# A gated convolution layer, two group norms and a 3x3 convolution: stage 2 as five products on resident tiles, fed per strip

**Profile.** The page is one execution under the profiler, slowest core; times in us unless marked ns, Lnnn a source line. Parts: engine busy times, 40 slices in busy tenths (PEclk is TensorE's granted clock), DMA queues, the critical chain, the costliest instruction groups (busy, mean ns, idle before and its releaser), DMA issues.

```text
span 1003.7 us, 9883 instructions; the slowest of 8 cores (979.0 to 1003.7 us)
## 1 busy us (share of the span) xinstructions
PE 790.6 (79%) x3180; PEld 304.4 (30%) x3180; DVE 506.5 (50%) x746; ACT 360.8 (36%) x519; POOL 229.9 (23%) x132
## 2 busy tenths in 40 slices
PE   0000088998888778889898978599999999999998
PEld 0000034444333333334343333133333333333332
DVE  5588769998778877779787975320000000000000
ACT  0000123665445554446455544532222222222222
POOL 0000022454444444345444542510000000000000
PEclk9999999999989999989999998899999999999999
DMA  8999703799999999999999998968999999999997
GB/s 277 311 336 334 264 3 99 200 254 278 257 258 267 261 265 262 253 266 287 270 280 273 291 285 263 276 219 272 303 312 293 293 302 308 312 302 295 303 301 243
DMA packets 111177, 269.18 MB, mean 268 GB/s; under 512 B 12479, under 2 KB 21055, under 8 KB 111127
## 3 DMA queue, kind: packets, MB, share of 16 engines
q1 hardware_dynamic: 96096, 230.06, 79.7%
q10 hardware_dynamic: 15031, 38.50, 9.8%
HBM read 192.77 MB, written 75.74 MB: 268 GB/s over the span
## 4 chain that ended last, share of the span: by engine, by line
DMA 45%; PE 37%; SPq 11%; DVE 3%; issue 2%; ACT 2%; POOLq 0%; POOL 0%; ACTq 0%; DVEq 0%
PE ps L576 27%; DMA y_scratch<-xt 23%; DMA xt<-x_dram 9%; DMA win<-y_scratch 6%; DMA im<-pooled_scratch 4%; SPq L253 4%; SPq L252 3%; PE ps L500 3%; PE ps L518 3%; SPq L228 3%; PE ps L541 2%; DVE bnx L631 2%; DMA pooled_scratch<-statT 2%; PE ps L510 1%; SPq L240 1%
## 5 line engine op out<-in xcount | busy, mean ns | idle before, releaser
L576 PE MATMUL ps<-win,c_s 128*64 128x512 f32 x1024 | 241.3, 592 | 0.0
L333 POOL TENSOR_TENSOR xt<-xt,mixed 128x1024 f32<-128x1024 f32 x64 | 150.5, 2352 | 263.7 <-DVE hmax L688 236.3
L541 PE MATMUL ps<-im,att_s 126*64 126x512 f32 x512 | 142.1, 681 | 71.3 <-DMA im<-pooled_scratch 69.3
L454 ACT ACTIVATE work<-ps,py 128x512 f32<-128x512 f32 x128 | 87.9, 687 | 249.5 <-PE ps L576 249.5
L500 PE MATMUL ps<-xt,mix_s 128*128 128x512 f32 x256 | 134.4, 650 | 8.5 <-ACT mixed L403 8.5
L576 PE MATMUL ps<-win,c_f 128*64 128x512 f32 x512 | 132.2, 594 | 3.0 <-DMA win<-y_scratch 2.9
L403 ACT ACTIVATE mixed<-ps,px 128x1024 f32<-128x1024 f32 x64 | 71.3, 1113 | 166.2 <-PE ps L518 166.2
L717 DVE SCALAR_TENSOR_TENSOR mixed<-mixed,ps 128x1024 f32<-128x1024 f32 x64 | 78.0, 1219 | 92.1 <-ACT ps L434 92.0
L518 PE MATMUL ps<-work,mix_s 128*128 128x512 f32 x256 | 122.4, 601 | 0.9 <-DVE work L708 0.9
L321 POOL TENSOR_TENSOR vsum<-xt 128x512 f32<-128x512 f32 x64 | 81.5, 1273 | 164.6 <-DMA xt<-x_dram 115.1
L576 PEld LDWEIGHTS ps<-win,c_s 128*64 128x64 f32 x1024 | 73.0, 136 | 146.8 <-issue 146.8
(11 more groups left out here) (78 smaller groups left out, 349.1 us busy)
## 6 DMA issues: line engine op xcount, KB each, us to landing
win<-y_scratch SPq DMA_DIRECT2D x64, 1024.0 KB, 9.3
im<-pooled_scratch SPq DMA_DIRECT2D x128, 451.5 KB
xt<-x_dram SPq DMA_DIRECT2D x112, 512.0 KB, 15.7
y_scratch<-xt SPq DMA_DIRECT2D x64, 512.0 KB, 10.9
out_dram<-work ACTq DMA_DIRECT2D x63, 512.0 KB, 8.0
im<-pooled_scratch SPq DMA_DIRECT2D x128, 56.4 KB
pooled_scratch<-zeros ACTq DMA_DIRECT2D x16, 260.0 KB
pooled_scratch<-statT SPq DMA_DIRECT2D x120, 32.0 KB, 8.4
```

Source lines behind the costliest of these rows:

```text
L333: pool.tensor_tensor(xt[:, slot, :], xt[:, slot, :], mixed[:, n % MRING, :], ALU.add)\
L454: act.activation(ot[:, slot, u, :], c3_bank(i, u), ACT.Identity, bias=py[:, 9:10])\
L541: last = pe.matmul(att_banks(n)[64 * h:64 * h + 64, r, :], att_s[0:TAPS, :], im[0:TAPS, slot, h, r * SROW:r * SROW + W], start=True, stop= ...
L576: last = pe.matmul(bank[64 * g:64 * g + 64, :], w, win[:, slot, 2 * g + u, dx:dx + W], start=(at == 0), stop=(at == 2))
```

**Starting point.**

- median (lowest to highest): 1016.52 us (1011.08 to 1050.52)
- the profiled execution: time / span of the slowest core: 1005.86 us / 1003.7 us
- stage 0 (load, statistics of x): 0 to 117 us
- from there to the first prod of stage 1: to 129 us
- stage 1: to about 656 us
- stage 2: 660 us to the end
- PE / DVE / ACT / POOL busy: 790.6 / 506.5 / 360.8 / 229.9 us
- DMA: 269.18 MB, mean 268 GB/s

**Computes.**

```python
# layer 0; _gn is a group norm over 16 groups of two channels
m, a = max and mean over 2x2 patches of xb = _gn(x)
gate = sigmoid((m + a) * mlp_w + 2 * mlp_b)
cat  = concatenate([xb * gate, xb])                 # 64 channels
out  = conv1x1(cat, conv_w) + conv_b                # 32 channels
att  = conv7x7(concatenate([max_c(out), mean_c(out)]), convout_w) + convout_b
y = x + sigmoid(att) * out
# layer 1
result = y + conv3x3(_gn(y), weight) + bias
```

**Patch.** Stage 2 no longer reads windows. The ring xt has 26 slots. A tile's y is written by the final addition into the slot of the tile before (x of tile n lies in slot n + 1), with a row's 256 even columns first and the 256 odd ones behind them. The y of the last 25 tiles stays in the ring; the other 39 are stored and loaded again, backwards, as whole tiles, into slots that come free. Stage 2 goes from the last four tiles to the first ("quads", 16 of them). For each output row it forms five products over half rows: one on the sums of neighbouring columns, two that give the even columns and two that give the odd ones, with weights prepared for them; the results of the first are added to both of the others. A product contracts over the 32 partitions of a strip only, and gives 64 outputs (the strip's own two rows) or 32 (one row of the neighbouring strip). VectorE forms the column sums and, with ScalarE, puts an output together. Stage 0 ends with the tiles that stage 1 begins with, so that fewer x tiles are read twice (39 for 48), and the gate's argument is formed for five tiles there. The taps are loaded for each strip by itself: 112 rows of 512 columns four times a tile, in place of 126 rows of 1032 twice; the 7x7 convolution has 32 outputs for each matmul, not 64. Pooled rows are stored once, not twice, and by ScalarE. Preparations of stage 2's weights lie in GpSimd's part of stage 1, and matmuls that only keep TensorE active stand before stage 1.

```diff
-WIN7 = K7 + 2
-TAPS = WIN7 * 2 * K7
-TAPS_8 = (WIN7 - 1) * 2 * K7
+TAPS_ROW = 2 * K7
+IM_ROWS = K7 + 1
...
-XRING = 16
+XRING = 26
 MRING = 10
 IMRING = 3
-WRING = 3
+QUADS = TILES // 4
+VRING = 12
...
+PRODUCTS = ((0,), (1, 2), (3, 4))
+RESIDENT = XRING - 1
+STORED = TILES - RESIDENT
...
-CHUNKS = list(range(1, TILES)) + [0]
-def slot_uses(slot):
-    return len(range(slot, TILES, XRING))
+LANDING = [*range(RESIDENT, TILES), *range(RESIDENT)]
+EARLY = 5
+EARLY_AFTER = [LANDING.index(1 + 3 * k) for k in range(EARLY)]
+AGG_FIRST = TILES - 22
+LATE_ADDS = (TILES - 7, TILES - 5, TILES - 3, TILES - 1)
+def paced(first, n):
+    return first + n * PACE[0] // PACE[1]
+def y_turn(k):
+    return (STORED - 1 - k) // XRING
+def x_slot(n):
+    return (n + 1) % XRING
...
+        def taps(k, s):
+            return bass.AP(pooled_d.tensor, (k * ROWS + 2 * s) * 2 * SROW, [[SROW, 2 * IM_ROWS], [1, K7], [1, W]])
...
-                for h in range(2):
-                    sp.dma_start(im[0:TAPS_8, slot, h, :], taps(n, h)).then_inc(im_in[slot], 16)
-                    sp.dma_start(im[TAPS_8:TAPS, slot, h, :], last_taps(n, h)).then_inc(im_in[slot], 16)
+                for s in range(SUB):
+                    tile = min(n + s // 2, TILES - 1)
+                    if s % 2 == 0:
+                        sp.wait_ge(pooled_out[tile % 3], 16 * (tile // 3 + 1))
+                    sp.dma_start(im_rows(n, s), taps(n, s)).then_inc(im_in[slot], 16)
...
+            def load_y(k):
+                slot = k % XRING
+                sp.wait_ge(y_out[slot], 16 * (k // XRING + 1))
+                sp.wait_ge(set_done[ODD], last_read(k) + 1)
+                sp.dma_start(xt[:, slot, :], y_d[k]).then_inc(y_in[slot], 16)
...
+            for q in range(QUADS):
+                sp.wait_ge(out_whole, q + 1)
+                for a in range(2):
+                    for j in range(2):
+                        sp.dma_start(out_rows(quad_base(q) + 2 * a + j),
+                                     ot[64 * a:64 * a + 64, q % 2, j, :, :].rearrange("p (a b) w -> p a (b w)", a=2))\
+                            .then_inc(o_out[q % 2], 16)
+                for k in reversed(range(STORED)):
+                    if last_read(k) == q:
+                        load_y(k)
...
-                    pool.tensor_tensor(xt[:, slot, :], xt[:, slot, :], mixed[:, n % MRING, :], ALU.add)\
-                        .then_inc(y_done, 1)
+                    pool.tensor_tensor(*y_terms(n), ALU.add).then_inc(y_done, 1)
...
+            for q in range(QUADS):
+                slot = q % 2
+                for kind in (SUMS, EVEN, ODD):
+                    banks = (3 * q + kind) % 2 * 4
+                    act.wait_ge(set_done[kind], q + 1)
+                    if kind == SUMS:
+                        if q >= 2:
+                            act.wait_ge(z_read, q - 1)
+                        act.activation(zs[slot], ps[:, banks:banks + 4, :], ACT.Identity, bias=py[:, 9:10])\
+                            .then_inc(z_out, 1)
+                    else:
+                        if q >= 2:
+                            act.wait_ge(o_out[slot], 64 * (q // 2))
+                        act.activation(by_strip(ot[:, slot, :, 2:4, kind - EVEN:W:2]),
+                                       ps[:, banks + 2:banks + 4, :].rearrange("p s (j w) -> p s j w", j=2), ACT.Copy)\
+                            .then_inc(copied[kind], 1)
...
+            pe.wait_ge(bnx_done, TILES - 9)
+            keep_warm(12)
+            pe.wait_ge(bnx_done, TILES - 1)
+            keep_warm(2)
...
-                        for h in range(2):
-                            last = pe.matmul(att_banks(n)[64 * h:64 * h + 64, r, :], att_s[0:TAPS, :],
-                                             im[0:TAPS, slot, h, r * SROW:r * SROW + W], start=True, stop=True)
+                        for s in range(SUB):
+                            last = pe.matmul(att_banks(n)[s * C:(s + 1) * C, r, :], att_s[0:TAPS, r, :],
+                                             im_rows(n, s), start=True, stop=True)
...
-            pe.wait_ge(conv_ready, 1)
-            for i in range(TILES):
-                slot = i % WRING
-                pe.wait_ge(win_in[slot], 16 * (i // WRING + 1))
-                for u in range(2):
-                    if i >= 2:
-                        pe.wait_ge(out_done[u], i - 1)
-                    bank = c3_bank(i, u)
-                    for at, dx in enumerate((1, 0, 2)):
-                        w = c3_f[:, :] if dx == 1 else c3_s[:, dx, :]
-                        for g in range(2):
-                            last = pe.matmul(bank[64 * g:64 * g + 64, :], w, win[:, slot, 2 * g + u, dx:dx + W],
-                                             start=(at == 0), stop=(at == 2))
-                    last.then_inc(c3_done[u], 1)
+            def operand(kind, tile, count, row, lanes, at):
+                if tile in (-1, TILES):
+                    return (mrow2 if kind == 0 else mrow)[lanes, at]
+                if kind == 0:
+                    part = pair_sums[lanes, v_slot(tile):v_slot(tile) + count, row * HW2 + at.start:row * HW2 + at.stop]
+                else:
+                    first = row * W + HW2 * (kind in (1, 2))
+                    part = xt[lanes, tile % XRING:tile % XRING + count, first + at.start:first + at.stop]
+                return part if count == 2 else part[:, 0, :]
+            def product(kind, weights, out_lanes, bank, tile, row, lanes, start, stop):
+                to, at = {2: (slice(1, HW2), slice(0, HW2 - 1)), 4: (slice(0, HW2 - 1), slice(1, HW2))}\
+                    .get(kind, (slice(0, HW2), slice(0, HW2)))
+                place = v_slot if kind == 0 else lambda tile: tile % XRING
+                if tile >= 0 and tile + 1 < TILES and place(tile + 1) == place(tile) + 1:
+                    return pe.matmul(ps[out_lanes, bank, :].rearrange("p (t j) -> p t j", t=2)[:, :, to], weights,
+                                     operand(kind, tile, 2, row, lanes, at), start=start, stop=stop)
+                for t in range(2):
+                    last = pe.matmul(ps[out_lanes, bank, t * HW2 + to.start:t * HW2 + to.stop], weights,
+                                     operand(kind, tile + t, 1, row, lanes, at), start=start, stop=stop and t == 1)
+                return last
+            def own(m):
+                q, kind = divmod(m, 3)
+                base, banks = quad_base(q), m % 2 * 4
+                if kind == SUMS:
+                    pe.wait_ge(v_done, TILES - base)
+                else:
+                    for k in range(base, base + 4):
+                        y_there(pe, k)
+                if m == 1:
+                    pe.wait_ge(y_ready, 1)
+                    pe.wait_ge(conv_ready, 6)
+                if m >= 2:
+                    set_left(pe, m - 2)
+                for row in range(2):
+                    for w in PRODUCTS[kind]:
+                        for strip in range(SUB):
+                            lanes = slice(strip * C, strip * C + C)
+                            for a in range(2):
+                                last = product(w, c3_in[lanes, w, row, :, :].rearrange("p a c -> p (a c)"),
+                                               slice(64 * a, 64 * a + 64), banks + strip, base + 2 * a, row, lanes,
+                                               row == 0 and w == PRODUCTS[kind][0], False)
+                last.then_inc(own_done, 1)
+            def neighbours(m):
+                q, kind = divmod(m, 3)
+                base, banks = quad_base(q), m % 2 * 4
+                pe.wait_ge(own_done, m + 1)
+                if m == 0:
+                    pe.wait_ge(conv_ready, 10)
+                if kind == SUMS:
+                    pe.wait_ge(v_done, min(TILES - base + 1, TILES))
+                else:
+                    y_there(pe, base - 1)
+                for w in PRODUCTS[kind]:
+                    for strip in range(SUB):
+                        lanes = slice(strip * C, strip * C + C)
+                        for a in range(2):
+                            below, above = (strip + 1) % SUB, (strip - 1) % SUB
+                            product(w, c3_next[lanes, w, 1, :], slice(64 * a, 64 * a + C), banks + below,
+                                    base + 2 * a - (strip == SUB - 1), 1, lanes, False, w == PRODUCTS[kind][-1])
+                            last = product(w, c3_next[lanes, w, 0, :], slice(64 * a + C, 64 * a + 64), banks + above,
+                                           base + 2 * a + (strip == 0), 0, lanes, False, w == PRODUCTS[kind][-1])
+                last.then_inc(set_done[kind], 1)
+            pe.wait_ge(conv_ready, 2)
+            for m in range(0, 3 * QUADS, 2):
+                own(m)
+                own(m + 1)
+                neighbours(m)
+                neighbours(m + 1)
...
+            def column_sums(tile):
+                if tile >= STORED:
+                    wait_y(dve, tile)
```

(115 more changed lines are left out.)

408 lines of the change are left out of this document (245 added, 163 removed).

**Predicted.** DMA engines and their queue were taken to bound stage 1, TensorE stage 2. Stage 1 (465 us from about 125) ends at 590; 8 between stages, 250 of products and 10 of stores give span 858, median 862 us (795 to 945).

**Effect.** Faster: a run takes 15.1% less time than it did.

The changed kernel takes 859.71 us (856.47 to 863.04, four runs) against 1014.1 us of the kernel before in the same comparison: a ratio of 0.8486, with a 95% interval of 0.8433 to 0.8539. The profiled execution took 863.04 us, with a span of 861.2 us. The ratio is of the fast runs and leaves out one slow run of the kernel before, of 1050.52 us.

A forecast was written before the change was run, and what follows sets the result against it.

The forecast's parts named there:

- the 6.8 us a tile: Stage 1: 6.5 us a tile plus some contention, giving 435 us, and with 30 to drain 465.
- The earlier gate arguments: Start of stage 1: forming them earlier saves some 5 us, so stage 1 begins at about 125 us.
- The division of bytes by one rate: Stage 1: about 128 MB become 102, which take 385 us at 264 GB/s.
- matmuls on different strips run beside each other: Stage 2: four strips run beside each other as well as column halves; products take 208 to 277 us.
- the way to the slower side (1440 us): Stage 2: only column groups run together; own rows 555 us, neighbour rows 278; chance 0.04 of slower by over 2%.
- The own rows: Stage 2: 2560 instructions, eight at once, take 54 ns each, 139 us.
- The doubt: Stage 2: neighbour rows, sixteen at once, could take 69 us; issue every 27 ns doubted, so up to twice that.
- the 250 us taken for the products: Stage 2: 250 us chosen from 208 to 277 for 5120 instructions, with VectorE and ScalarE below it.
- The tail: End of stage 2: 10 us for the last stores.

**Why the prediction was right, and where its parts were off.**

- **The total** was forecast at 862 us and measured at 859.71. Two terms were off in opposite directions, by more than this difference: stage 1 was forecast to take 465 us and to end at 590, and took 439 and ended at 566; the span from the first product of stage 2 to the end was forecast at 260 us and took 286. That they nearly cancel, -24 and +26 us, is luck: the sum agrees better than its parts deserve.
- **The main cause of the gain**, in stage 1 (87 of the 142 us between the two spans): the DMA engines held it before, at 265 to 279 GB/s over the eight cores, and the change moves some 26 MB less there at about the same rate, so that TensorE and VectorE set the pace instead, at 6.47 us a tile in the middle of the stage against 8.0. TensorE's waits for taps went from 51.5 to 58.9 us in 400 to 0.7 to 3.3 in 340. Shown from both sides: with 25 MB of stores added to the changed kernel in stage 1 it took 919.0 us, 59 more; with 33 MB of taps left out of the kernel before it took 957.4 us, 62 less. The strongest other reading, that an x load waiting in the queue for a y store to land held stage 1 (114 us of such waits in 400), fell: with that wait loosened and the bytes unchanged the kernel before took 1017.05 us against 1016.45.
- **The step of stage 1 that was mis-sized** is the 6.8 us a tile, taken as 6.5 plus contention. There was next to none: the steady step is 6.47 us, and 64 x 0.33 us are 21 of the 26 us by which the term was too long. The earlier gate arguments, taken to save some 5 us, saved 3 on the profiled core and 7 in the median over the cores.
- **The division of bytes by one rate** (128 MB against 102 MB at 264 GB/s) gave the right verdict, but is too simple. With half-length taps the DMA engines moved 216 to 239 GB/s on the eight cores and were still busy 0.96 to 1.04 of the time, and stage 1 ended 52 us earlier. The division gives 125 us; TensorE's own pace would have allowed 86. Leaving out the second store of the pooled rows, only 2.1 MB, ended stage 1 17 us earlier, where its bytes are 8 us, at a ratio of 0.9781 (0.9669 to 0.9893). Storing y in rows twice as long, at equal bytes, gave nothing that can be told (0.9936, 0.9817 to 1.0056). How the rest of the 86 us divides between fewer stores, fewer loads and the changed order was not isolated; of the order one part is priced, as letting x loads wait for more recent y stores cost the changed kernel 10 us in one run.
- **Stage 2: matmuls on different strips run beside each other.** This held, and the way to the slower side (1440 us) did not come about. The own rows run eight at once: in the timeline eight weight loads begin every 0.43 us, 54 ns an instruction, as forecast. Before, two ran at once, 433 ns a pair: 1536 instructions, about 332 us, where the new products are about 207 us at their rates. From its first product to the end, stage 2 shrank by 52 us; what took the rest of the 125 stands in the points below. The Trainium skill, "TensorEngine Tiling (Array Packing)", Tiling Modes, lists eight independent tiles of 32x64; the trace agrees, with 0.43 us for eight.
- **Stage 2: the doubt was at the wrong place.** The doubt was that neighbour rows, sixteen at once, could not be issued every 27 ns. They can, within a group: 128 of them take 4.38 us (667.84 to 672.22, below), and less the 0.83 us of the change of form that is 28 ns each. What was left out was that change of form, from 64 to 32 outputs and back. So the 250 us taken for the products are near the 246.6 measured without the loads of y, but not for the reason given.

The weight loads of one pair of groups, in the run without the loads of y (start us, us, instruction, count, idle before):

```profile
666.82 0.21 PEld L724 LDWEIGHTS ps<-xt,c_in 32*64 32x64 f32 x8 [0.22 <-issue]
667.84 0.28 PEld L724 LDWEIGHTS ps<-xt,c_next 32*32 32x32 f32 x32 [0.81 <-issue]
...
669.58 1.81 PEld L724 LDWEIGHTS ps<-xt,c_next 32*32 32x32 f32 x63 [0.30 <-issue]
672.22 0.23 PEld L724 LDWEIGHTS ps<-im,c_in 32*64 32x64 f32 x16 [0.83 <-issue]
```

In these rows the loads pause within a form for 0.22 to 0.33 us, and at a change for 0.81 to 0.83 us. From the last group of one form to the first of the next it is 1.02 us (666.82 to 667.84), where groups otherwise follow in 0.43: 0.59 us more. There are 48 changes, so an estimate from this row is 28 us. With the 207 us of the products (2560 x 54 ns and 2560 x 27 ns) that makes 235 of the 246.6 us measured without the loads of y. TensorE's waits in that stretch for VectorE (3.6 us), ScalarE (1.2) and nothing visible (1.0) are 6 more, and the last 6 us are not accounted for. "TensorEngine Tiling (Array Packing)" of the Trainium skill, Key Properties, says that changing the tiling mode drains TensorE; the 0.8 us pauses agree.

- **What the prediction had no term for** is the 24 us that the loads of y add to those products. With the loads left out the kernel took 844.3 us, the waits of TensorE for nothing visible fell from 12.0 to 1.0 us, and the granted clock stayed at 1.00 from 585 us to the last products, where with the loads it was 0.83 in a stretch of 10 us with, or just behind, each of the three longest halts. The halts are waits for TensorE's instructions. The profile counts 59 transfers of 16 KB, 0.97 MB together, in the instruction queue q8, where the kernel before had 26, for 7372 matmuls and as many weight loads against 3180; that is one more transfer for every 254 more instructions. On the eight cores TensorE stood still 30 times for over 0.9 us, and 29 times went on 1.1 to 1.6 us after one of these transfers had landed. That the halts go with the traffic of the loads, and end with the landing of an instruction block, is shown. Why a block comes too late beside that traffic is not: the transfer itself took 0.96 us in the median with the loads of y and without them. The Trainium skill, "Runtime: NRT & Kernel Launch", Instruction fetch mechanics, tells of blocks of 16 KiB that an engine fetches by DMA and finds the cost mostly hidden; the size agrees with the 16 KB here, and the cost was not hidden here, up to 3.1 us a halt on the profiled core.
- **The tail** was 15 us from the last product to the end, where 10 were taken: two pairs of additions and a short one on VectorE until 849.1 us, and then the last four stores.

**What to carry to other kernels.**

When a queue waits for a transfer to land, ask first whether the DMA engines have anything to spare: here, loosening one wait only moved it (114 us at one line became 116 us at another), and landing times shrank when less was in flight (12.1 to 7.7 us). Take bytes away or put bytes in, and see whether the engines' step moves. When matmuls are packed onto strips of the array, count the changes of form (a pause of 0.8 us each here, about 0.6 more than between groups of one form) before the issue rate. Count the instructions too, since a dense stream of short matmuls next to heavy loads can run out of code: compare the moment at which each unexplained halt ends with the landings in the instruction queue. A total that agrees is no proof of its parts: compare stage by stage, and over all cores. Halving the tap rows and adding stores seemed to be worth 37 and over 60 us of stage 1, and were worth 55 and 54 in the median of the eight.

**What the runs showed of the hardware that was not expected.**

- DMA engines with a busy share near 1.00 moved 265 to 279 GB/s over the eight cores, 280 to 292 with 25 MB of stores added, and 216 to 239 with half-length taps: the share says that they have work, not how much they get done.
- Sixteen float32 matmuls of 32x32 beside each other take 27 to 28 ns an instruction, weight loads included, and a change between 32x64 and 32x32 is a pause of about 0.8 us in the weight loads, some 0.6 us more than the ordinary step.
- TensorE can halt for up to 3.1 us (4.8 us on another core) in the middle of a group with no operand missing, and goes on 1.1 to 1.6 us after a 16 KB instruction block has landed; without the loads of y beside it, no halt was over 0.7 us on the profiled core.
